# Edge stage of a graph layer: radial rows turned behind the sums of their super-tile

## The chip, the cores and the metric

The kernel runs on one core of a Trainium2 chip. The metric is the device time of one launch in microseconds (us), the median of three runs.

## The reference

A graph layer: normalised node features go through a message-passing network over 40,000 edges and a linear attention, and then through a mixture of experts. The part that matters here is the message passing. Each edge has 20 radial values and a weight; they give a filter W, which multiplies the features of the edge's source node, and the products are summed by destination node.

```python
h = shifted_softplus(f_ij @ Wf1 + bf1)
W = (h @ Wf2 + bf2) * rcut_ij[:, None]
m_s = s2 * W[:, :2 * F]
m_v = (v2.reshape(e, 2 * F, 3) * W[:, 2 * F:4 * F, None]).reshape(e, 6 * F)
...
agg = jax.ops.segment_sum(x_ij, idx_i, num_segments=n)
```

Only the first 2F + 6F columns of the sums are used in the result.

## The kernel before

An earlier stage writes a list of edge records; a record holds 128 hidden radial values, one-hot factors for the sums and the index of the source node. The edge stage works through it in tiles of 128 edges, four tiles to a super-tile, six super-tiles to a pass of a loop. For each super-tile TensorE turns the four 128x128 blocks of radial values (`turn_hidden`), ScalarE copies them to `hT`, TensorE multiplies them with `wf2` (`filters`) on top of a bias that ScalarE has put in the PSUM bank (`seed`), VectorE multiplies the filters with the gathered node rows (`messages`), and TensorE adds the messages up by destination (`sums`), which ScalarE stores (`store_sums`). The filters run three tiles (LEAD) ahead of the sums, and the turns two to three super-tiles ahead: in every odd super-tile the turns of two super-tiles are done at once. In each engine the work runs in program order, so ScalarE's two last seeds of a super-tile stand behind the copy to `hT`. TensorE waits for all of a super-tile's four seeds ahead of the three filters of the next super-tile that follow its first filter.

Of the kernel before, what the change touches and what calls it, by code (L numbers as in the profile page):

```python
# [141 lines left out]
def gps_layer(nc, t, out):  # L142
    ctx = ExitStack()
    with ctx:
# [1050 lines left out]
        with ExitStack() as agg_ctx:  # L1195
# [5 lines left out]
            with ExitStack() as edge_ctx:  # L1201
# [17 lines left out]
                def n_passes(eng):  # L1219
                    return eng.value_load(passes[0:1, 0:1], min_val=MINIT, max_val=MAXIT)  # L1220

                if True:
# [141 lines left out]
                    @block.tensor  # L1364
                    def _(pe):
                        n = n_passes(pe)

                        def turn_hidden(u, st, landed):
                            pe.wait_ge(rec_in[u], landed)
                            for j in range(TS):  # L1370
                                ins = nc.tensor.transpose(TP[u % 2][:, j * P:(j + 1) * P], er[:, u, j, 0:P], ident)  # L1371
                            ins.then_inc(turned_h, 1)

                        def filters(k):

                            for q in range(P // W):
                                at = (k % TS) * P + q * W
                                ins = nc.tensor.matmul(WP[k % TS][q * W:(q + 1) * W, :], hT[:, (k // TS) % 2, at:at + W], wf2[:],  # L1378
                                                       start=False, stop=True, skip_group_check=True)
                            ins.then_inc(w_mm, 1)  # L1380

                        def sums(u, st):

                            pe.wait_ge(made, st * (2 * TS) + 2 * TS)
                            pe.wait_ge(sums_read, st + 1)
                            for j in range(TS):
                                nc.tensor.matmul(SUMS[j * W:(j + 1) * W, 0:4 * P], er[:, u, j, RO:RO + W],  # L1387
                                                 msg[:, (u % 2) * TS + j, 0:4, :].rearrange("p c f -> p (c f)"),
                                                 start=False, stop=True, skip_group_check=True)
                            for v in range(1, 4):  # L1390
                                for j in range(TS):
                                    ins = nc.tensor.matmul(SUMS[j * W:(j + 1) * W, 4 * P:8 * P].rearrange("w (c f) -> w c f", f=P)[:, 0:v + 1:v, :],  # L1392
                                                           er[:, u, j, RO + v * W:RO + (v + 1) * W],
                                                           msg[:, (u % 2) * TS + j, 3 + v:8:4 - v, :],
                                                           start=False, stop=(v == 3), skip_group_check=True)
                            ins.then_inc(summed, 1)

                        pe.sem_inc(w_mm, 2 * TS)
                        pe.sem_inc(summed, 2)
                        pe.wait_ge(front_over, 1)  # L1400
                        for k in range(TS):
                            nc.tensor.matmul(WP[k][:], ident, wf2[:], start=True, stop=True)
                        pe.wait_ge(msg_clear, 1)
                        for k in range(2):
                            ins = nc.tensor.matmul(SUMS[:, k * 4 * P:(k + 1) * 4 * P], ident, msg[:, 0, 0:4, :].rearrange("p c f -> p (c f)"),
                                                   start=True, stop=True)
                        ins.then_inc(opened, 1)
                        turn_hidden(0, 0, 16 * TS)
                        pe.wait_ge(h_done, 1)
                        pe.wait_ge(seeded, LEAD)  # L1410
                        for k in range(LEAD):
                            filters(k)
                        turn_hidden(1, 1, 16 * TS)
                        turn_hidden(2, 2, 16 * TS)
                        def super_tiles(it, nu, last):
                            for u in range(nu):
                                st = it * NU + u
                                pe.wait_ge(seeded, st * TS + TS)
                                filters(u * TS + LEAD)
                                if not last or u + 1 < nu:  # L1420
                                    pe.wait_ge(h_done, st + 2)
                                    pe.wait_ge(seeded, st * TS + (TS + LEAD))
                                    for k in range(LEAD):
                                        filters((u + 1) * TS + k)
                                for d in (2, 3):
                                    if u % 2 and (not last or u + d < nu):
                                        turn_hidden((u + d) % NU, st + d, it * (16 * TS) + 16 * TS * (1 + (u + d) // NU))
                                sums(u, st)

                        with pe.Fori(0, n) as it:  # L1430
                            super_tiles(it, NU, False)
                        super_tiles(n, ENDS, True)


# [639 lines left out]
```

## Time and profile before

| | |
|---|---|
| time, median of 3 (lowest to highest) | 1503.57 us (1503.35 to 1507.23) |
| profiled execution, its own time / its span | 1502.04 us / 1500.3 us |
| mean granted clock of TensorE, over the span | 0.953 |
| edge stage | about 446 to 968 us of the span, 82 super-tiles |
| turns (line 1371) | 328 records in the stage, 8 in an odd super-tile; 40 odd super-tiles have them |
| 560 to 980 us: TensorE waiting for a seed ahead of the filters (matmul / weight load) | 0.7 / 23.4 us |
| 550 to 700 us: TensorE busy | 148.91 of 150.00 us, granted clock 1.00 |
| 550 to 700 us: VectorE, ScalarE, GpSimd busy | 116.61, 90.94, 90.22 us of 150.00 us |

Busy times of the engines overlap. Weight loads (PEld) run beside the matmuls of the same engine, so their idle time is not lost as such. fp32 matmuls leave two records per instruction, so that four tiles of filters give 32 records.

### The profile page before, as it was taken

Reading aid. Unit: us, or ns where it says so; the run is one execution under the profiler, and the core shown is the slowest. Engines: PE = TensorE matmul, PEld = TensorE weight load, DVE = VectorE, ACT = ScalarE, POOL = GpSimd, SP = SyncE. Lnnn points to the kernel's source line nnn. Section 1 sums busy time; section 2 is a strip of 40 time slices with the busy share of each in tenths; the row PEclk is TensorE's granted clock in tenths of the full one; section 3 lists DMA queues with packets and bytes.
Section 4 is the critical chain, followed back from the end, with each engine's and each line's share of the span. In section 5 each row is a group of like instructions: output and inputs, shape, how many; then the busy total and the mean of one; then the engine's idle time right before and its main releaser. Section 6 shows DMA issues by size and latency. Waiting matters only on the chain.

```text
span 1500.3 us, 28387 instructions
## 1 busy us (share of the span) xinstructions
PE 1352.4 (90%) x8675; PEld 602.7 (40%) x8676; DVE 989.9 (66%) x2481; ACT 624.4 (42%) x1097; POOL 755.7 (50%) x772
## 2 busy tenths in 40 slices
PE   6557998878869999999999999884999999999997
PEld 4243444434533333333333333372433343433333
DVE  7945666667838777777777777765555565546554
ACT  5454555554525666666666666572111111111110
POOL 4777777777766556665556565604412211211121
PEclk9787999989979999999999999986999999999999
DMA  5665333333249888888888888582352551524513
GB/s 199 227 213 168 114 114 114 111 114 114 97 130 303 251 250 249 251 251 251 250 250 252 250 251 250 160 325 62 72 167 57 192 185 28 196 71 142 193 28 95
DMA packets 125876, 262.54 MB, mean 175 GB/s; under 512 B 21073, under 2 KB 64808, under 8 KB 125147
## 3 DMA queue, kind: packets, MB, share of 16 engines
q0 software_dynamic: 48416, 141.37, 30.8%
q1 hardware_dynamic: 77410, 120.57, 24.3%
q8 instruction: 23, 0.38, 0.1%
q14 instruction: 27, 0.22, 0.0%
HBM read 204.35 MB, written 63.66 MB: 179 GB/s over the span
## 4 chain that ended last, share of the span: by engine, by line
PE 61%; POOL 23%; issue 9%; DVE 4%; DMA 2%; ACT 1%; DVEq 0%; POOLq 0%; SPq 0%; ACTq 0%
POOL edge_list L456 21%; PE psum L1378 19%; PE psum L1873 17%; PE psum L1885 8%; PE psum L1392 7%; PE psum L1387 5%; PE psum L1371 3%; POOL slot_list L1805 1%; DMA out_x<-out_sums 1%; PE psum L1880 1%; DVE msg L1346 1%; DMA slot_list<-pair,slots 0%; PE psum L1576 0%; PE psum L637 0%; ACT aggT L1444 0%
## 5 line engine op out<-in xcount | busy, mean ns | idle before, releaser
L1263 POOL DMA_INDIRECT shared<-node_table,shared x328 | 310.8, 948 | 207.3 <-DVE msg L1344 114.5
L456 POOL DMA_INDIRECT edge_list<-rec,place x313 | 318.1, 1016 | 95.5 <-issue 95.5
L1378 PE MATMUL psum<-wf,hT 128*32 128x512 f32 x2624 | 306.7, 596 | 5.1 <-issue 2.2
L1346 DVE TENSOR_TENSOR msg<-shared,psum 128x768 f32<-128x768 f32 x328 | 310.7, 947 | 0.0
L1873 PE MATMUL psum<-shared,zT 128*64 128x512 f32 (+1 forms) x960 | 295.5, 596 | 1.5 <-DVE zT L1991 1.5
L1301 ACT COPY psum<-bias 128x512 f32<-128x512 f32 x328 | 193.4, 591 | 174.0 <-DVE msg L1346 132.6
L1344 DVE TENSOR_TENSOR msg<-shared,psum 128x256 f32<-128x256 f32 x328 | 136.8, 417 | 129.9 <-PE psum L1378 112.8
L1873 PEld LDWEIGHTS psum<-shared,zT 128*64 128x64 f32 (+1 forms) x960 | 114.1, 159 | 180.5 <-issue 178.6
L1833 POOL DMA_DIRECT2D ids<-slot_list x20 | 11.6, 579 | 289.3 <-DVE zN L1960 266.3
L1885 PE MATMUL psum<-shared,hidT 128*64 128x512 f32 (+1 forms) x480 | 152.7, 596 | 1.5 <-DVE hidT L2012 1.5
L1378 PEld LDWEIGHTS psum<-wf,hT 128*32 128x32 f32 x2624 | 81.1, 110 | 180.2 <-issue 134.4
L471 PE MATMUL psum<-wf,fT 128*128 128x512 f32 (+1 forms) x158 | 98.0, 705 | 59.8 <-DVE rec L894 59.6
L1392 PE MATMUL psum<-msg,shared 128*32 128x256 f32 x1968 | 121.2, 379 | 0.0
L1938 ACT ACTIVATE sg<-psum 128x512 f32<-128x512 f32 x42 | 25.1, 597 | 209.7 <-PE psum L1873 209.7
L2006 DVE TENSOR_TENSOR hid<-sg,psum 128x512 f32<-128x512 f32 x42 | 28.9, 688 | 117.5 <-PE psum L1873 117.5
L2012 DVE STREAM_TRANSPOSE hidT<-hid 32x128 f32<-32x128 f32 x336 | 101.7, 303 | 5.0
L1960 DVE STREAM_TRANSPOSE zN<-zb 32x128 f32<-32x128 f32 x336 | 101.5, 302 | 4.3
L1307 ACT COPY shared<-psum 128x1024 f32 x82 | 82.8, 1009 | 31.2 <-PE psum L1392 31.0
L1392 PEld LDWEIGHTS psum<-msg,shared 128*32 128x32 f32 x1968 | 63.9, 110 | 77.3 <-issue 49.1
L1387 PE MATMUL psum<-msg,shared 128*32 128x512 f32 x656 | 86.4, 598 | 1.4 <-DVE msg L1346 1.4
L1885 PEld LDWEIGHTS psum<-shared,hidT 128*64 128x64 f32 (+1 forms) x480 | 54.3, 158 | 81.5 <-issue 66.3
L735 ACT ACTIVATE soft<-psum 128x512 f32<-128x512 f32 (+1 forms) x79 | 46.5, 589 | 88.8 <-PE psum L471 87.2
(355 smaller groups left out, 1510.9 us busy)
## 6 DMA issues: line engine op xcount, KB each, us to landing
shared<-edge_list SPq DMA_DIRECT2D x332, 130.0 KB
shared<-in_L_ffn_w_gate SPq DMA_DIRECT2D x8, 2048.0 KB, 9.1
shared<-in_L_ffn_w_up SPq DMA_DIRECT2D x8, 2048.0 KB, 14.7
shared<-in_L_ffn_w_down SPq DMA_DIRECT2D x8, 2048.0 KB, 19.4
shared<-node_table,shared POOLq DMA_INDIRECT x328, 3.9
edge_list<-rec,place POOLq DMA_INDIRECT x313, 2.6
raw<-in_records SPq DMA_DIRECT2D x19, 256.0 KB, 3.6
xrow<-in_x SPq DMA_DIRECT2D x10, 250.0 KB
```

The lines of the kernel that those rows point to most:

```text
L456: nc.gpsimd.indirect_dma_start(out=edge_list, out_offset=bass.IndirectOffsetOnAxis(ap=place[:n_, c:c + 1].bitcast(U32), axis=0), in_=rec[: ...
L1263: nc.gpsimd.indirect_dma_start(out=gat[:, k % G, :], out_offset=None, in_=table, in_offset=bass.IndirectOffsetOnAxis(ap=ix, axis=0)).then_ ...
L1301: nc.scalar.copy(WP[k % TS][:], bias[:]).then_inc(seeded, 1)
L1344: nc.vector.tensor_tensor(m[:, 0:8:7, :], g[:, 0:P].unsqueeze(1).to_broadcast([P, 2, P]), w[:, 0:2 * P].rearrange("p (a f) -> p a f", a=2) ...
L1346: nc.vector.tensor_tensor(m[:, 1:7, :].rearrange("p (a i) f -> p a i f", a=2), g[:, P:D].rearrange("p (i f) -> p i f", i=3).unsqueeze(1).t ...
L1378: ins = nc.tensor.matmul(WP[k % TS][q * W:(q + 1) * W, :], hT[:, (k // TS) % 2, at:at + W], wf2[:], start=False, stop=True, skip_group_che ...
L1387: nc.tensor.matmul(SUMS[j * W:(j + 1) * W, 0:4 * P], er[:, u, j, RO:RO + W], msg[:, (u % 2) * TS + j, 0:4, :].rearrange("p c f -> p (c f)" ...
L1392: ins = nc.tensor.matmul(SUMS[j * W:(j + 1) * W, 4 * P:8 * P].rearrange("w (c f) -> w c f", f=P)[:, 0:v + 1:v, :], er[:, u, j, RO + v * W: ...
L1873: ins = nc.tensor.matmul(dest[lo:hi, :], zT[:, j, lo:hi], w[u][:, j, h_ * D:(h_ + 1) * D], start=(j == 0), stop=(j == DJ - 1), skip_group_ ...
L1885: ins = nc.tensor.matmul(Y[lo:hi, :], hidT[:, m, lo:hi], wdown[u][:, m, :], start=(m == 0), stop=(m == HM - 1), skip_group_check=True)
L1960: ins = nc.vector.transpose(zN[q * W:(q + 1) * W, :, i * W:(i + 1) * W], zb[i * W:(i + 1) * W, :].rearrange("t (j p) -> t j p", j=DJ)[:, : ...
L2012: ins = nc.vector.transpose(hidT[q * W:(q + 1) * W, 0:DJ, i * W:(i + 1) * W], hid[i * W:(i + 1) * W, 0, :].rearrange("t (j p) -> t j p", j ...
```

## The change

In each odd super-tile, the turns of the radial rows for the super-tiles two and three ahead are issued behind the sums of the super-tile; before, they stood between its filters and its sums. Nothing else changes.

```diff
                                 pe.wait_ge(seeded, st * TS + (TS + LEAD))
                                 for k in range(LEAD):
                                     filters((u + 1) * TS + k)
+                            sums(u, st)
                             for d in (2, 3):
                                 if u % 2 and (not last or u + d < nu):
                                     turn_hidden((u + d) % NU, st + d, it * (16 * TS) + 16 * TS * (1 + (u + d) // NU))
-                            sums(u, st)
```

## Rows read from the trace of the kernel before

**Rows 1.** Timeline, TensorE, 711.5 to 725.6 us: start us, us, engine line.

```profile
711.79 3.85 PE L1378 MATMUL psum<-wf,hT 128*32 128x512 f32 x32
715.58 1.09 PE L1371 MATMUL psum<-const,shared 128*128 128x128 f32 x8
716.60 1.06 PE L1387 MATMUL psum<-msg,shared 128*32 128x512 f32 x8
...
718.78 3.62 PE L1378 MATMUL psum<-wf,hT 128*32 128x512 f32 x32
722.21 1.04 PE L1387 MATMUL psum<-msg,shared 128*32 128x512 f32 x8
```

**Rows 2.** Timeline, ScalarE, the same stretch: copy to hT, then two seeds.

```profile
716.35 0.59 ACT L1295 COPY hT<-psum 128x512 f32<-128x512 f32 x1 [0.27 <-PE psum L1371]
716.83 0.59 ACT L1301 COPY psum<-bias 128x512 f32<-128x512 f32 x1
717.88 0.59 ACT L1301 COPY psum<-bias 128x512 f32<-128x512 f32 x1 [0.46 <-issue]
```

## Prediction

> In the edge stage TensorE runs almost without a gap, so its order of work and the few waits inside it set the pace. Two super-tiles take about 12.6 us: the odd one with the radial rows turned 6.99 us, the even one 3.43 us of filters and, as in the odd one, about 2.18 us of sums [rows 1]. The change moves the eight transposes (1.02 us from their start to the start of the sums) and removes no work [rows 1].
>
> What it moves is the release of ScalarE. In an odd super-tile ScalarE copies the rows just turned to hT between its second and third seed, and the three filters behind the first one of the next super-tile wait for all four seeds. Before, the copy starts 0.77 us after the turns, and the last seed ends at 718.47, ahead of the next filters (718.78) [rows 1, 2]. After, the turns start about 2.2 us later, when the sums end. The copy starts 0.77 us behind them, two seeds follow at 0.48 us each and the last takes 0.59 us [rows 2]: ready at 2.3 to 2.4 us after the turns start, while the second filter would be due at 1.02 + 0.86 = 1.88 us (0.86 is a quarter of 3.43). A new wait of 0.45 to 0.55 us thus stands in every even super-tile. Against it, the wait inside the odd filters goes, for those filters then begin later: 3.79 us against 3.43 us in the even one, of which I give back 0.2 to 0.35 us [rows 1]. Net 0.1 to 0.35 us per pair, likeliest 0.2; with 40 pairs +8 us.
>
> The strongest way to the other side is that the two late seeds come in time all the same, because switching TensorE to the turns and back costs less behind the sums: then only the odd wait goes, 0.25 us times 40, and the time is about 1493 us.
>
> I predict 1511.5 us, with a range of 1503 to 1518 us; chances: faster 0.08, same 0.22, slower 0.70.

## The result, and the profile after

The changed kernel is slower by about half a per cent.

| | before | after |
|---|---|---|
| time, median (lowest to highest), 5 runs each | 1503.57 us (1502.20 to 1507.23) | 1511.94 us (1510.45 to 1514.11) |
| ratio, 95% interval | | 1.0056 (1.0042 to 1.0070) |
| profiled execution, its span | 1500.3 us | 1508.7 us |
| granted clock of TensorE, 470 to 960 us | 1.00 | 1.00 |
| TensorE busy, 470 to 960 us | 486.36 of 490.00 us | 477.33 of 490.00 us |

The edge stage holds the loss. The view of the first line of the sums (count: ns min/median/max, start of the first to start of the last, us) gives the same 656 records in a longer stretch. Before:

```profile
L1387 PE MATMUL psum<-msg,shared x656: 592/592/617, 457.3 to 967.0; 128*32 128x512 f32 x164
```

After:

```profile
L1387 PE MATMUL psum<-msg,shared x656: 592/592/617, 454.3 to 974.4; 128*32 128x512 f32 x164
```

509.7 us became 520.1 us, 10.4 us more; one record takes as long as before. The stage's own start lies some us earlier or later from one execution to the next (457.3, 454.3); nothing of the change lies ahead of it. Of the 8.4 us by which the profiled span grew, this start gave back 3.0, the stretch took 10.4, and 1.0 us lies behind it.

The timeline of TensorE after, one odd and one even super-tile, answers to [rows 1]:

```profile
713.99 3.62 PE L1378 MATMUL psum<-wf,hT 128*32 128x512 f32 x32
717.43 1.04 PE L1387 MATMUL psum<-msg,shared 128*32 128x512 f32 x8
...
719.70 1.09 PE L1371 MATMUL psum<-const,shared 128*128 128x128 f32 x8
720.72 1.07 PE L1378 MATMUL psum<-wf,hT 128*32 128x512 f32 x8
722.12 2.78 PE L1378 MATMUL psum<-wf,hT 128*32 128x512 f32 x24 [0.33 <-ACT psum L1301]
724.72 1.04 PE L1387 MATMUL psum<-msg,shared 128*32 128x512 f32 x8
...
726.87 3.62 PE L1378 MATMUL psum<-wf,hT 128*32 128x512 f32 x32
```

Two super-tiles now take 726.87 - 713.99 = 12.88 us. The odd filters take 3.44 us (before 3.79) and the even ones 724.72 - 720.72 = 4.00 us (before 3.43). Between the even ones' first filter (8 records) and the other three (24) stands a new wait for a seed of ScalarE; the matmul row shows only the last 0.33 us of it, because an earlier matmul still counts as running. The second filter was due 0.86 us after the first, at 721.58, so the whole wait is 722.12 - 721.58 = 0.54 us.

The timeline of ScalarE in the same stretch answers to [rows 2]:

```profile
717.62 0.59 ACT L1301 COPY psum<-bias 128x512 f32<-128x512 f32 x1 [0.61 <-DVE msg L1346]
720.47 0.58 ACT L1295 COPY hT<-psum 128x512 f32<-128x512 f32 x1 [2.26 <-PE psum L1371]
720.95 1.11 ACT L1301 COPY psum<-bias 128x512 f32<-128x512 f32 x2
```

ScalarE stands 2.26 us ahead of the copy to hT, before 0.27 us. The two seeds behind it run back to back and end at 722.06, and TensorE's filters start at 722.12. Those filters also read what the copy writes to hT, but the copy ends at 720.47 + 0.58 = 721.05, ahead of the 721.58 at which the second filter was due: it is the seeds that they wait for. Over the stretch from 470 to 960 us, the groups by line (idle before them and its releasers come last) were, before:

```profile
L1378 PE MATMUL psum<-wf,hT 128*32 128x512 f32 x2480 | 288.4, 594 | 3.6 <-issue 2.2 <-ACT psum L1301 0.7
L1295 ACT COPY hT<-psum 128x512 f32<-128x512 f32 x78 | 45.5, 583 | 10.5 <-PE psum L1371 10.5
```

and after:

```profile
L1378 PE MATMUL psum<-wf,hT 128*32 128x512 f32 x2444 | 285.1, 595 | 12.7 <-ACT psum L1301 12.7
L1295 ACT COPY hT<-psum 128x512 f32<-128x512 f32 x76 | 44.3, 583 | 86.0 <-PE psum L1371 86.0
```

### The profile page after: what moved, and what is told of

The parts are those of the page before. It is cut to its first block, busy times and chain, and to the rows that moved or that the text cites. A ratio compares the mean times of both kernels' runs of the same rounds, so it can differ in the third digit from the quotient of the medians.

```text
span 1508.7 us, 28387 instructions
## 1 busy us (share of the span) xinstructions
PE 1356.3 (90%) x8675; PEld 601.9 (40%) x8676; DVE 990.7 (66%) x2481; ACT 618.6 (41%) x1097; POOL 751.5 (50%) x772
## 4 chain that ended last, share of the span: by engine, by line
PE 57%; POOL 23%; issue 9%; DVE 3%; ACT 3%; DMA 3%; ACTq 1%; SPq 0%; POOLq 0%; DVEq 0%
POOL edge_list L456 21%; PE psum L1378 17%; PE psum L1873 17%; PE psum L1885 8%; PE psum L1392 7%; PE psum L1387 5%; ACT psum L1301 2%; PE psum L1371 2%; POOL slot_list L1805 1%; DMA out_x<-out_sums 1%; ACTq L197 1%; PE psum L1880 1%; DMA slot_list<-pair,slots 0%; PE psum L1491 0%; PE psum L1576 0%
## 5 line engine op out<-in xcount | busy, mean ns | idle before, releaser
L1378 PEld LDWEIGHTS psum<-wf,hT 128*32 128x32 f32 x2624 | 73.6, 110 | 193.9 <-issue 106.4
L1295 ACT COPY hT<-psum 128x512 f32<-128x512 f32 x82 | 47.8, 583 | 99.9 <-PE psum L1371 99.9
```

## The experiments

Theory A: the loss is two seeds held up on ScalarE behind a copy that the later turns release later. Theory B: TensorE loses by the place of the turns itself, by switches or by sums that now meet messages not yet made. Four kernels tell them apart; each was compared with runs of the kernel before on the same chip (median 1503.84 us).

**The changed kernel, copy behind the seeds**

```diff
-if j == 1 and (not last or u + 2 < ENDS):
+if j == (TS - 1 if u % 2 else 1) and (not last or u + 2 < ENDS):
     copy_hidden(u, it * NU + (u + 2))
```

> The changed kernel, with ScalarE's copy to hT put behind all four seeds in the odd super-tiles (before: behind the second). Theory A (the loss is the two seeds held behind the copy, which the late turns release late): the copy ends 0.77 + 0.59 = 1.36 us after the turns start and the second filter of the even super-tile is due at 1.88 us, so the wait of 0.57 us ahead of it goes; part of the odd filters' wait (about 0.2 us) comes back; a pair takes 12.45 to 12.65 us in place of 12.83, and the time is 1498 to 1505 us. Theory B (TensorE loses by the place of the turns itself: switches to and from 128x128 blocks, or sums that now meet messages not yet made): order on ScalarE does not matter, 1510 to 1514 us.

Measured: 1504.86 us, ratio to the kernel before 0.9999 (0.9984 to 1.0014). TensorE's order is that of the changed kernel, and the whole loss is gone; the stretch of the sums is 509.8 us (before 509.7). The timeline of TensorE:

```profile
703.09 3.85 PE L1378 MATMUL psum<-wf,hT 128*32 128x512 f32 x32
706.76 1.04 PE L1387 MATMUL psum<-msg,shared 128*32 128x512 f32 x8
...
709.03 1.09 PE L1371 MATMUL psum<-const,shared 128*128 128x128 f32 x8
710.05 3.64 PE L1378 MATMUL psum<-wf,hT 128*32 128x512 f32 x32
713.51 1.04 PE L1387 MATMUL psum<-msg,shared 128*32 128x512 f32 x8
...
715.67 3.85 PE L1378 MATMUL psum<-wf,hT 128*32 128x512 f32 x32
```

And of ScalarE, the last seed and the copy to hT:

```profile
709.18 0.59 ACT L1301 COPY psum<-bias 128x512 f32<-128x512 f32 x1 [0.60 <-DVE msg L1346]
709.81 0.59 ACT L1295 COPY hT<-psum 128x512 f32<-128x512 f32 x1
```

The even filters run through in 3.46 us (4.00 in the changed kernel); the odd ones take 3.67 us in place of 3.44, so a wait of 0.23 us is back there. A pair takes 12.58 us. Theory A holds, theory B falls. The copy to hT still ends 710.40 - 709.03 = 1.37 us after the turns start (1.35 us in the changed kernel), so the copy itself was not what the filters waited for.

**The kernel before, copy behind the seeds**: the same edit on the kernel before.

> The kernel before, with the same move of the copy behind the four seeds in the odd super-tiles. Theory A: nothing is held up there in the kernel before (last seed ends ahead of the next filters; the copy now ends some 0.5 us later, still ahead of the second filter), so 1503 us, within 2 us. If the move of the copy is a gain by itself, this kernel gains as much as the changed one does by it, some 8 us: 1495 us.

Measured: 1504.54 us, ratio 1.0006 (0.9991 to 1.0020). The move of the copy is worth nothing where the turns are early; it only takes away what the change had put in.

**The changed kernel, turns between the two halves of the sums**

```diff
 def sums(u, st, turns):
     ...
     for j in range(TS):
         nc.tensor.matmul(SUMS[j * W:(j + 1) * W, 0:4 * P], ...)
+    turns()
     for v in range(1, 4):
```

> The turns of an odd super-tile stand between its 512-wide sums (0.87 us) and its 256-wide ones (1.3 us): again one block of turns, the sums again right behind the filters, but the copy released 1.3 us earlier than in the changed kernel. Theory A: last seed 2.42 us after the turns start, second filter due at 1.02 + 1.3 + 0.86 = 3.2 us, so no wait in the even super-tile, and the odd one's wait comes back: 1502 to 1506 us. Theory B, by the sums that meet messages too early: as the changed kernel, 1510 to 1514 us.

Measured: 1501.58 us, 0.4 us under the range; ratio 0.9993 (0.9980 to 1.0007), no difference from the kernel before. The timelines of TensorE and ScalarE:

```profile
713.36 1.04 PE L1387 MATMUL psum<-msg,shared 128*32 128x512 f32 x8
714.34 1.09 PE L1371 MATMUL psum<-const,shared 128*128 128x128 f32 x8
715.36 1.50 PE L1393 MATMUL psum<-msg,shared 128*32 128x256 f32 x24
716.68 3.62 PE L1378 MATMUL psum<-wf,hT 128*32 128x512 f32 x32
720.11 1.04 PE L1387 MATMUL psum<-msg,shared 128*32 128x512 f32 x8
```

```profile
715.11 0.59 ACT L1295 COPY hT<-psum 128x512 f32<-128x512 f32 x1 [1.13 <-PE psum L1371]
715.59 1.11 ACT L1301 COPY psum<-bias 128x512 f32<-128x512 f32 x2
```

The first half of the sums stands right behind the filters, as in the changed kernel, so early sums are not the cause. ScalarE still stands 1.13 us ahead of the copy, but the last seed ends at 716.70, before the second filter of the even super-tile is due (716.68 + 0.86 = 717.54): 3.43 us, no wait.

**The changed kernel, copy released 0.43 us later**

```diff
-    act.wait_ge(turned_h, st + 1)
+    act.wait_ge(turned_h, st + 1 + both)    # both = 1 for odd u, 0 in the last round
```

> The changed kernel, with the copy to hT in the odd super-tiles waiting for the turns of both super-tiles, 0.43 us later than for the first alone; TensorE's order is untouched. Theory A: the two seeds behind the copy come 0.43 us later, and so do the even filters behind them: 39 pairs, +17 us on the changed kernel, 1525 to 1531 us. Theory B: as the changed kernel, 1510 to 1514 us.

Measured: 1532.10 us, ratio 1.0188 (1.0171 to 1.0205); 1 us above the range. The first line of the sums:

```profile
L1387 PE MATMUL psum<-msg,shared x656: 592/592/617, 458.8 to 996.0; 128*32 128x512 f32 x164
```

537.2 us against 520.1 us in the changed kernel: 17.1 us, or 0.44 us for each of the 39 pairs, as theory A has it. One even super-tile on TensorE, and the copy on ScalarE:

```profile
719.64 1.09 PE L1371 MATMUL psum<-const,shared 128*128 128x128 f32 x8
720.66 1.07 PE L1378 MATMUL psum<-wf,hT 128*32 128x512 f32 x8
722.50 2.78 PE L1378 MATMUL psum<-wf,hT 128*32 128x512 f32 x24 [0.77 <-ACT psum L1301]
```

```profile
720.85 0.59 ACT L1295 COPY hT<-psum 128x512 f32<-128x512 f32 x1 [2.69 <-PE psum L1371]
```

The copy starts 1.21 us after the turns (0.77 us in the changed kernel, 720.47 - 719.70), and the even super-tile's later filters 2.86 us after them (2.42 us): both 0.44 us later. Nothing on TensorE was moved; a later copy alone moves its filters by as much. Of the 20 us between the medians, some 3 us are not in this stretch and are not explained here.

## Why the prediction was right

In what follows the turns are the transposes of the radial rows, the filters the matmuls on the turned rows, a seed ScalarE's copy of the bias into a PSUM bank, and a pair one odd and one even super-tile.

- **Slower, because the new place of the turns releases ScalarE late: right.** The changed kernel took 1511.94 us (ratio 1.0056, 1.0042 to 1.0070); 1511.5 us was forecast. The main cause is the order on ScalarE: in an odd super-tile its copy of the turned rows stands ahead of two of the four seeds that the next super-tile's filters wait for. With the turns behind the sums, ScalarE stood 2.26 us ahead of that copy (before 0.27 us), with two seeds queued behind it, and the filters waited 0.54 us. With the copy moved behind the seeds, and TensorE's order as changed, the kernel took 1504.86 us, no different from the kernel before (ratio 0.9999, 0.9984 to 1.0014). With the copy released 0.43 us later still, it took 1532.10 us, and the stretch of the sums grew by 0.44 us per pair.
- **That ScalarE does not pass the waiting copy** is what its timeline shows: it stood idle from 718.21 to 720.47 us although the messages that the two seeds wait for were done at 718.78 and 719.98 us, and the seeds ran from 720.95 us on, right behind the copy. With the copy moved, the same seeds were done before it. The Trainium skill, page "PSUM — Partial Sum Buffer", section "Engine vs sequencer instructions", says that the queues of ScalarE, VectorE and GpSimd are strictly first in, first out; the trace agrees: a seed ready at 718.78 us ran at 720.95 us, behind the copy.
- **New wait of 0.45 to 0.55 us in the even super-tile: right.** By the forecast the last seed was ready 2.3 to 2.4 us after the turns start and the second filter due at 1.88 us; that difference is 0.42 to 0.52 us, a little under the 0.45 to 0.55 us that was written. The filters behind the seed started 722.12 - 719.70 = 2.42 us after the turns, a wait of 0.54 us. The even filters took 4.00 us against 3.43 us, 0.57 us more; the other 0.03 us go with their place right behind the turns, since they took 3.46 us there without the wait, in the kernel with the copy moved.
- **The odd super-tile's wait goes: right, but the gap that it was read from is not all wait.** The odd filters went from 3.79 to 3.44 us, 0.35 us, the upper end of the 0.2 to 0.35 us given back. With the copy moved and the turns still behind the sums they took 3.67 us, so 0.23 us were a wait for a seed; the other 0.12 us, argued from the two traces, are TensorE's switch from the 128x32 filters to the 128x128 turns. That cost did not vanish with the move: after, the turns start 719.70 - 717.43 = 2.27 us behind the start of the sums, where filters had started 2.18 us behind it. So 0.09 us of what the odd filters gave back were lost again in front of the turns. The Trainium skill, page "TensorEngine Tiling (Array Packing)", section "Key Properties", says that a change of tiling mode drains TensorE. The gap of about 0.1 us is in line with that; the rows do not show the drain itself.
- **The sum: right, and closer than its terms.** In the pair read before (711.79 to 724.36 us) and after (713.99 to 726.87 us): +0.57 - 0.35 + 0.09 = +0.31 us, as 12.88 us less 12.57 us; told by cause, the new wait of 0.54 us less the old one of 0.23 us. In 13 of the 39 pairs between 465 and 965 us the odd filters of the kernel before took 3.97 to 3.98 us, so there the change gave back about 0.2 us more, and the mean growth of a pair is 0.24 us. 0.2 us was forecast as the likeliest, 0.1 to 0.35 us as the span. That the total came within 0.5 us of the forecast is partly luck: the stretch of the sums grew by 10.4 us in the profiled executions, not by 8, and in them the stage began 3.0 us earlier, which nothing in the change explains.
- **The way to the other side** (the two late seeds come in time all the same, only the odd wait goes, 1493 us) did not happen, and it had the link between the two waits wrong. With the late seeds repaired the kernel takes 1504.86 us and not 1493, as the odd wait of 0.23 us comes back when the even filters no longer run late: it goes only because the new, longer wait comes ahead of it. By the traces the odd wait is the end of a chain from the even super-tile's first filter over VectorE's four messages (1.2 us each) to the last seed, which the place of the turns does not shorten; this is read from the traces and was not tried by itself.

## What to carry to other kernels

When work on one engine is moved later, follow its consumer's queue: what stands behind the consumer in program order is late too, even if it has nothing to do with what was moved. Here transposes that came some 2 us later held up two bias copies that could have run at 718.78 and 719.98 us by their own inputs, while the copy ahead of them started at 720.47 us. The remedy is to put a consumer whose result is not needed at once behind the work that others wait for. Here that took back the loss and no more (1504.86 us against 1503.84 us in the kernel before), as a wait removed at one place came back at the next one; so read the whole period of the loop and not one gap.

## What the runs showed of the hardware that was not expected

A block of turns (eight 128x128 transposes) costs TensorE about 0.12 us on the way in, behind filters (3.79 us up to the turns, 3.67 us with the same wait and sums behind them) as behind sums (2.27 us up to the turns, 2.15 us up to filters in the even super-tile of the same trace). What stands right behind the turns takes some 0.03 us longer (filters 3.46 us against 3.43, sums 2.18 against 2.15). The eight transposes took 1.02 us up to the next 128x32 matmul, before the sums as before the filters (716.60 - 715.58 and 720.72 - 719.70). So in these rows the place of the block made no difference to its cost on TensorE.

Beside that, the start of the edge stage moved between executions: the first sums started at 454.3 us in one and at 461.2 us in another of the profiled executions, while the sums' stretch was the same to 0.4 us in the kernel before and in the three variants that took as long as it did (509.7, 509.8, 510.1 and 509.8 us). A change confined to a stage is read more sharply from the stage's own stretch than from the total.
